# Transposes copied ahead of the exponentials, the product with V cut in two, and the gate of a chunk within one unit

### What is the reference?

```python
attn1 = softmax(q1 @ k1.T / sqrt(32)); attn2 = softmax(q2 @ k2.T / sqrt(32))   # per batch and head
out = (attn1 - lam * attn2) @ v
x = layernorm(x + out @ o_w.T)
g = silu(x @ w1q.T) * (x @ w3q.T)          # w1q, w3q, w2q: weights rounded to -s, 0, +s
x = layernorm(x + g @ w2q.T)
```

### Which lines change?

ScalarE copies a transpose ahead of the exponential of the same half, not behind it. The product with V is issued half in its first part and half in its second, not whole in its first part. For a hidden chunk, the tanh goes ahead of the unit's first exponential, the gate on VectorE ahead of the second maximum, the upper part (gate_hi) behind the first exponential, and the lower part (gate_lo) to the end of that same unit; the upper and lower part were in the unit after. take_o_lo goes behind the inversion of the sums.

```diff
--- before.py
+++ after.py
@@ -474,12 +474,12 @@
             for t in range(2):
                 pe.wait_ge(evacuated[t], G * (qn + 1))
             pe.wait_ge(v_in, 16 * (qn // QT + 1))
-            for c in range(SC):
-                for h in range(G):
-                    last = nc.tensor.matmul(pv_bank[h * DH:(h + 1) * DH, :], v_st[:, c, h * DH:(h + 1) * DH],
-                                            mixT[:, (G * qn + h) % T_RING, c, :], start=c == 0, stop=c == SC - 1)
+        for c in range(part_ * SC // 2, (part_ + 1) * SC // 2):
+            for h in range(G):
+                last = nc.tensor.matmul(pv_bank[h * DH:(h + 1) * DH, :], v_st[:, c, h * DH:(h + 1) * DH],
+                                        mixT[:, (G * qn + h) % T_RING, c, :], start=c == 0, stop=c == SC - 1)
+        if part_:
             last.then_inc(pv_done, 1)
-        else:
             if s in Y_HALF:
                 t, y_half = Y_HALF[s]
                 pe.wait_ge(y_ok, t + 1)
@@ -746,8 +746,6 @@
                 take_y_hi(act, s)
         elif kind == "projection":
             take_hi(act, k, side_bank(s))
-        elif kind == "hidden":
-            tanh(act, s, k, which)
 
     def last_y_hi(act, tt):
         act.wait_ge(l_flipped, tt + 1)
@@ -778,17 +776,20 @@
             if p == 0:
                 split_first_x_hi(act, 1, 2)
         for u in range(END):
-            if u - 2 in SLOT and SLOT[u - 2][0] == "hidden":
-                gate_hi(act, u - 2, *SLOT[u - 2][1:])
             if u - 2 in SLOT and SLOT[u - 2][0] == "pv":
                 take_o_hi(act, u - 2, SLOT[u - 2][1])
             for a in range(2):
+                if 0 <= u - LAG < UNITS:
+                    evacuate(act, u - LAG, a)
+                of_gate = u - 1 in SLOT and SLOT[u - 1][0] == "hidden"
+                if a == 0 and of_gate:
+                    tanh(act, u - 1, *SLOT[u - 1][1:])
                 if u < UNITS:
                     exponentials(act, u, a)
+                if a == 0 and of_gate:
+                    gate_hi(act, u - 1, *SLOT[u - 1][1:])
                 if a == 0:
                     scalar_take(act, u - 1)
-                if 0 <= u - LAG < UNITS:
-                    evacuate(act, u - LAG, a)
             for w in W_HI_AT.get(u, ()):
                 split_w_hi(act, w)
             if u in (FIRST_X1_SLOT - 1, FIRST_X1_SLOT):
@@ -966,7 +967,7 @@
         elif kind == "out":
             residual(dve, s, k)
         elif kind == "hidden":
-            gate(dve, s, k, which)
+            gate_lo(dve, s, k, which)
         elif kind == "down" and which == 1:
             residual2(dve, s, k)
 
@@ -1058,14 +1059,14 @@
                     maximum(dve, u, a)
                 if a == 0:
                     between_halves(dve, u)
-                    if u - 2 in SLOT and SLOT[u - 2][0] == "hidden":
-                        gate_lo(dve, u - 2, *SLOT[u - 2][1:])
-                    if u - 2 in SLOT and SLOT[u - 2][0] == "pv":
-                        take_o_lo(dve, SLOT[u - 2][1])
                     if 1 <= u <= UNITS:
                         invert(dve, u - 1)
                         if u % G == 0:
                             replicate(dve, u // G - 1)
+                    if u - 1 in SLOT and SLOT[u - 1][0] == "hidden":
+                        gate(dve, u - 1, *SLOT[u - 1][1:])
+                    if u - 2 in SLOT and SLOT[u - 2][0] == "pv":
+                        take_o_lo(dve, SLOT[u - 2][1])
             if u in (UNITS + 3, UNITS + 4):
                 last_residual(dve, u - UNITS - 3)
             vector_take(dve, u - 1)
```

### Where does the old version spend its time?

One profiled execution on the slowest core, in us unless ns is written; L12 is line 12 of the kernel. 1 busy time (PEld: TensorE's weight loads), 2 busy tenths in 40 slices (PEclk: granted clock), 3 DMA queues, 4 the chain that ended last, 5 costly groups with the idle time before them and its releaser, 6 DMA issues.

```text
span 1286.6 us, 30573 instructions
## 1 busy us (share of the span) xinstructions
PE 1200.9 (93%) x11482; PEld 946.0 (74%) x11482; DVE 999.9 (78%) x1857; ACT 1011.0 (79%) x2009; POOL 974.8 (76%) x649
## 2 busy tenths in 40 slices
PE   9798999999989999789999999999999999998898
PEld 7687887788767678567777777777777777776653
DVE  3587788887988987668878888888888887888543
ACT  3587787877878878689879898898898898999430
POOL 1577787667888879688878888888888888888222
PEclk9899999899999999999999999999999999999899
DMA  8779878686695965926072716162633536160300
GB/s 259 221 207 261 236 189 227 203 221 180 188 284 182 230 214 165 298 62 157 26 173 59 165 50 161 51 153 71 141 99 82 133 74 149 47 145 13 112 1 34
DMA packets 134466, 190.50 MB, mean 148 GB/s; under 512 B 14384, under 2 KB 74800, under 8 KB 133936
## 3 DMA queue, kind: packets, MB, share of 16 engines
q1 hardware_dynamic: 134320, 188.55, 53.8%
HBM read 133.83 MB, written 54.66 MB: 147 GB/s over the span
## 4 chain that ended last, share of the span: by engine, by line
PE 57%; DMA 10%; DVE 10%; issue 10%; ACT 7%; SPq 5%; POOL 0%; ACTq 0%; POOLq 0%; DVEq 0%
PE psum L435 13%; PE psum L422 12%; PE psum L448 10%; PE psum L479 8%; DMA k_st<-qk_parts 6%; DVE nmax L817 4%; PE psum L529 4%; PE psum L516 4%; SPq L1214 3%; PE psum L587 3%; ACT e L643 2%; PE psum L504 2%; ACT mixT L651 2%; DMA qk_parts<-p_out_hi 2%; PE psum L598 1%
## 5 line engine op out<-in xcount | busy, mean ns | idle before, releaser
L817 DVE TENSOR_REDUCE nmax<-psum 128x1 f32<-128x1024 f32 x512 | 623.6, 1218 | 157.4 <-PE psum L435 155.6
L643 ACT ACTIVATE e<-psum,nmax 128x1024 f32<-128x1024 f32 x512 | 575.4, 1124 | 182.2 <-DVE nmax L817 178.5
L1095 POOL TENSOR_TENSOR e<-e 128x1024 f32<-128x1024 f32 x254 | 603.1, 2374 | 21.2
L1092 POOL TENSOR_SCALAR e<-e,coef 128x1024 f32<-128x1024 f32 x254 | 284.3, 1119 | 196.7 <-DVE coef L828 196.4
L435 PE MATMUL psum<-k_st,q_st 96*128 96x512 f32 x1024 | 368.2, 441 | 40.8 <-DMA k_st<-qk_parts 18.7
L448 PEld LDWEIGHTS psum<-ident,e 128*128 128x128 f32 x2048 | 250.6, 142 | 106.1 <-issue 51.4
L448 PE MATMUL psum<-ident,e 128*128 128x128 f32 x2048 | 316.0, 277 | 9.3 <-ACT mixT L651 6.3
L651 ACT ACTIVATE mixT<-psum 128x512 f32<-128x512 f32 x512 | 309.8, 606 | 2.8 <-PE psum L448 2.8
L435 PEld LDWEIGHTS psum<-k_st,q_st 96*128 96x128 f32 x1024 | 168.9, 193 | 93.1 <-DMA k_st<-qk_parts 25.6
L479 PE MATMUL psum<-mixT,v_st 128*32 128x128 f32 x4096 | 126.8, 276 | 0.5
L479 PEld LDWEIGHTS psum<-mixT,v_st 128*32 128x32 f32 x4096 | 109.2, 111 | 12.6 <-issue 7.1
(11 more groups left out here) (109 smaller groups left out, 1260.8 us busy)
## 6 DMA issues: line engine op xcount, KB each, us to landing
k_st<-qk_parts SPq DMA_DIRECT2D x180, 256.0 KB, 6.3
q_st<-qk_parts SPq DMA_DIRECT2D x192, 128.0 KB, 4.3
q_raw<-in_wff SPq DMA_DIRECT2D x48, 352.0 KB, 4.3
qk_parts<-p_out_lo SPq DMA_DIRECT2D x64, 256.0 KB, 3.3
qk_parts<-p_out_hi SPq DMA_DIRECT2D x64, 256.0 KB, 3.9
p_w_raw<-in_w SPq DMA_DIRECT2D x40, 256.0 KB, 4.2
v_st<-v_rows SPq DMA_DIRECT2D x16, 512.0 KB, 4.2
w_ternary<-q_tern SPq DMA_DIRECT2D x24, 176.0 KB, 4.3
```

The lines of the kernel that those rows point to most:

```text
L643: nc.scalar.activation(e[:, n % E_RING, a, :], score_bank[a].rearrange("p b k -> p (b k)"), ACT.Exp, bias=nmax[:, a, n % 2:n % 2 + 1], acc ...
L817: nc.vector.tensor_reduce(nmax[:, a, n % 2:n % 2 + 1], score_bank[a], axis=AX.XY, op=ALU.max, negate=True).then_inc(maxed[a], 1)
L1092: nc.gpsimd.tensor_scalar(e[:, n % E_RING, 1, :], e[:, n % E_RING, 1, :], coef[:, n % SUMS:n % SUMS + 1], 1.0, ALU.mult, ALU.mult).then_in ...
L1095: nc.gpsimd.tensor_tensor(e[:, n % E_RING, 0, :], e[:, n % E_RING, 0, :], e[:, n % E_RING, 1, :], ALU.add).then_inc(blended_pool, 1)
```

### How long did it take before?

| what | value |
|---|---|
| median of 3 runs | 1289.16 us (1288.67 to 1292.57) |
| the profiled execution | 1288.39 us, span 1286.6 us |
| PE busy | 1200.9 us (93%) |
| ACT busy | 1011.0 us (79%) |
| DVE busy | 999.9 us (78%) |
| POOL busy | 974.8 us (76%) |
| L479, product with V, all 64 jobs | 126.8 us of PE |
| L651, copies of transposes, x512 | 309.8 us of ACT, 606 ns each |
| chain that ended last | PE 57%, DMA 10%, DVE 10%, issue 10%, ACT 7% |

### What happened to the run time?

Run time went up by 1.8%.

The change makes the kernel slower: median 1314.71 us (1309.27 to 1315.72, 6 runs) against 1289.58 us for the kernel before on the same chip. The ratio is 1.0175 with a 95% interval of 1.0153 to 1.0196. The profiled execution took 1309.27 us, with a span of 1307.3 us.

A forecast was written before the change was run, and what follows sets the result against it. ScalarE was taken to set the pace in units with a hidden chunk, with TensorE nearly always busy in both stages. Terms 29 - 12 - 3 = +14 us gave 1303 us, range 1272 to 1325.

The forecast's parts named there:

- the ring: Gate ahead of the second maximum in hidden units: closes a 4.30 us loop against 3.82, for 60 chunks +29 us.
- The product in two runs: Product with V cut before the next unit's scores: saves 12 us among the projections, about 3 us among the tiles.
- The copies ahead: ScalarE's copies ahead of exponentials fall into the time of the maximum and give nothing by themselves.
- The rival given: In most units no ring closes, copies buy back 0.48 us, product gives 15 us: about 1272 us; faster 0.28.

### Why the prediction came out, and which of its terms did not

The kernel after the change took 1314.71 us, where 1303 was forecast with 1272 to 1325 as the range. Direction and range held. The sum behind it was made of terms of which several were off, and the largest single cost was missing from it. That it still came within 12 us is partly luck, since a ring counted too dear stood in for part of the missing cost. Below, a pitch is the time from the start of one unit's first exponential to the next unit's. The gate's part of the change is the new places of tanh, gate, gate_hi, gate_lo and take_o_lo. The other two parts are the product with V in two runs and the copies ahead of the exponentials.

**Main cause.** The gate's part of the change costs 42.7 us on top of the other two parts (1314.71 us with it, 1272.00 without), and 42.9 us when it is made alone. It has two halves. The larger, 24.5 us, is the place of take_o_lo: moved ahead of the gate in the changed kernel, with nothing else touched, the time falls to 1290.23 us, and TensorE's wait for it ahead of the hidden products falls from 32.8 to 5.5 us. In the profiled executions this makes the twelve token tiles 19.9 us shorter (635.75 to 615.88 us). Of these, 10.9 us are 0.9 us in every tile, and 9.0 us go with six stretches of 3.4 us in which TensorE's granted clock was 0.5 of full speed in the changed kernel, and of which the other has none. The smaller half, 18.2 us (1290.23 less 1272.00), is the ring tanh, gate, second maximum, exponential, copy, next tanh, with at most 1.5 us for the early tanh by itself.

**The missed step: take_o_lo.** This is the VectorE operation that empties the bank of the product with V, and the change put it behind the gate. The prediction did not have this term. It looked at what the gate holds up on ScalarE and not at what else stands behind it on VectorE. o_lo doesn't depend on the tanh at all, but it was placed behind an operation that does, and it frees the PSUM bank that TensorE's next side job needs. In the unit where ScalarE also normalises two tiles, o_hi was finished at 892.20 us and o_lo ran at 893.88, so TensorE stood for 2.21 us; ten of the twelve tiles have such a stand. The Trainium skill says on its page "PSUM — Partial Sum Buffer", section "Engine vs sequencer instructions", that the queues of ScalarE, VectorE and GpSimd are strictly first in, first out. The trace agrees: VectorE sat idle for 1.84 us ahead of that gate, with o_hi, the input of o_lo, ready for the last 0.88 us (892.20 to 893.08) of it.

**The ring: right in kind, too large in size.** The prediction said that the gate ahead of the second maximum closes a ring of 4.30 us (VectorE's maximum waits for the gate, the gate for the tanh, and the next tanh for the exponential of that maximum and a copy) against a pitch of 3.82 us, 0.48 us more per hidden chunk, 29 us for 60 chunks. The ring is there: a kernel that had only the gate moved ahead of the second maximum, with the early tanh already in place, went from 1273.54 to 1302.37 us, with gate_hi (the ScalarE operation behind the gate) inside the ring as one more step of 0.26 us. In the changed kernel the ring measured 4.13 us. The prediction had taken 1.14 us from the tanh to the second gate operation from the kernel before, where the gate was held by a maximum in between; free of that it is 0.96 us. With take_o_lo out of the way the inner hidden units had a pitch of 4.03 to 4.16 us, and 3.75 to 3.80 us with no ring. That is about 0.35 us on four units of each of twelve tiles, or an estimated 17 us, beside 18.2 measured. So two misses, 0.13 us too much per unit and 60 units counted where about 48 pay, made the term 29 instead of 18 us.

**The early tanh.** It was not held to be a cost by itself, and it isn't: with the tanh alone moved the kernel took 1273.54 us beside 1272.00.

**The product in two runs: right in size, wrong in place.** The prediction gave it 15 us, 12 of them among the projections and 3 among the tiles. Alone it gave 11.4 us (1279.61 against 1291.04), about 10 us of it among the tiles (612.6 us of units down to 602.5) and none in the units ahead of them (520.4 to 520.7). The step that failed was to take all of TensorE's idle time among the projections for time lost behind the product. There the units became more even, but not shorter in sum: over the slots up to 98, the unit that starts the product fell from 5.29 to 4.75 us, and the other three rose from 4.24, 5.00 and 5.29 to 4.64, 5.16 and 5.38. Among the tiles ScalarE is busier than among the projections (89.0 us of 100 against 82.4 in the kernel before), and its 0.70 us of idle time behind the whole product went away with the split. That this is why the split pays only there is argued and not shown. Of the 10 us, 4.9 lie in two tiles in which TensorE's clock fell in the kernel before and not with the split, and whether the split prevents such falls is open.

**The copies ahead: not nothing.** The prediction said that they give nothing by themselves. They gave 7.6 us on top of the split (1279.61 to 1272.00). The pitch of inner hidden units, where ScalarE sets the pace, fell from between 3.77 and 4.03 us to between 3.75 and 3.80. The intervals of the kernels without and with this step against the kernel before (0.9868 to 0.9940 and 0.9819 to 0.9876) overlap a little, so the size of this term is less certain than its sign, and which wait it removes was read only from totals: ScalarE's wait for the maximum fell from 164.3 to 85.2 us, while a wait of 62.6 us for transposes came up.

**The sum.** Forecast +29 - 12 - 3 + 0 = +14 us. Measured +24.5 + 18.2 - 11.4 - 7.6 = +23.7 us, beside 1314.71 - 1289.58 = 25.1 us. The missing 24.5 us were made up for in part by a ring 11 us too dear, while the gains were 4 us too small. The rival given, that the ring would not close and the time be about 1272 us, is what the kernel does when the gate's part is left out (1272.00 us). Its condition did not come about: the copies didn't buy back the ring, as the copy behind the second exponential is one of the ring's own steps.

### What carries over to other kernels?

When an operation that waits for another engine is moved forward in an engine's program, list everything that stands behind it there, and ask for each whether it frees a buffer that a third engine is about to use: here an operation of 0.28 us, put behind the gate, cost 24.5 us, more than the 18.2 of the ring that the gate closed. Then follow the operation's input back around: if it passes an instruction that waits for what stands behind the new place, a ring is closed, and its length, step by step from the timeline, is a floor for the pitch of successive units, though the engines have idle time: here a ring of 4.13 us stood where the pitch had been 3.75 to 3.80, with ScalarE busy for 88 us of 100 and VectorE for 81. A bundle of moves is worth taking apart: two of the three parts here gave 19 us, and the third took 43.

### What I had not expected of the hardware

The durations at full clock were those of the kernel before: the maximum took 1220 ns in the mean against 1218, the exponential 1117 against 1124. The difference is in who waits for whom and in TensorE's granted clock, so that a stand of TensorE can be paid for twice. Over the whole execution the granted clock looks alike, 0.979 of full speed against 0.981, but among the token tiles the changed kernel has six stretches of 3.4 us at the lower of the two levels (1.2 of 2.4 GHz), and the kernel before has two. One of the six, with the matmuls of hidden products on either side of the fall:

```profile
840.48 0.40 PE L516 MATMUL psum<-f_y_hi,f_w 128*128 128x128 f16 x4 [2.21 <-DVE o_lo L872]
...
841.16 0.39 PE L516 MATMUL psum<-f_y_lo,f_w 128*128 128x128 f16 x4
...
842.68 0.63 PE L516 MATMUL psum<-f_y_hi,f_w 128*128 128x128 f16 x4
```

The window from 842.00 to 845.00 us shows a clock of 0.50 for it. The same four matmuls take 0.63 us there instead of 0.39. Each of the six falls came 0.5 to 1.5 us after TensorE had started again from a stand of 2.2 us for o_lo. Four of the ten stands of that length had no fall behind them, and why is open. With take_o_lo ahead of the gate both the stands and the falls are gone from the tiles, and the clock over the whole execution was 0.982 to 0.989 in all ten runs, against 0.973 to 0.979 in the six of the changed kernel. With only the gate's part of the change, every tile has a fall, and the time was 1333.94 us. With the gate ahead of the second maximum and take_o_lo early, no tile has one, so the ring's cost is not of this kind.
